# Attention stage: guest work placed by groups of exponentials, gate copied by VectorE and made with a tanh, division in eight pieces

**Profiler page.** The page is one execution under the profiler, slowest core; times in us unless marked ns, Lnnn a source line. Parts: engine busy times, 40 slices in busy tenths (PEclk is TensorE's granted clock), DMA queues, the critical chain, the costliest instruction groups (busy, mean ns, idle before and its releaser), DMA issues. The chain is left out here.

```text
span 1348.5 us, 16297 instructions
## 1 busy us (share of the span) xinstructions
PE 1086.2 (81%) x5850; PEld 384.9 (29%) x5850; DVE 815.1 (60%) x1141; ACT 955.5 (71%) x908; POOL 344.2 (26%) x230
## 2 busy tenths in 40 slices
PE   4647788777699985568997889888997888679996
PEld 3212333233344432212222212222221111134443
DVE  6679999999467747534753666345753300356664
ACT  4667656655388862167888877887878999558885
POOL 3026867668111103210330023100330000011110
PEclk9877999999799997779998999899998999879999
DMA  3001010000101100010101011010110111001112
GB/s 99 10 1 46 32 59 35 32 31 32 32 32 32 32 1 0 1 32 11 24 18 25 21 24 24 9 36 8 24 23 18 31 25 31 8 32 32 32 33 62
DMA packets 24208, 36.73 MB, mean 27 GB/s; under 512 B 7362, under 2 KB 11970, under 8 KB 24130
## 3 DMA queue, kind: packets, MB, share of 16 engines
q1 hardware_dynamic: 24130, 35.71, 9.8%
HBM read 16.82 MB, written 6.29 MB: 17 GB/s over the span
## 5 line engine op out<-in xcount | busy, mean ns | idle before, releaser
L1770 ACT ACTIVATE att_prob<-att_s_ps 128x1536 f32<-128x1536 f32 (+1 forms) x410 | 478.7, 1246 | 95.7 <-PE att_s_ps L1605 95.1
L1620 PE MATMUL att_o_ps<-att_prob,att_va 128*32 128x512 f32 x2048 | 281.9, 623 | 0.0
L1605 PE MATMUL att_s_ps<-att_q_st,att_k_st 32*128 32x512 f16 x1024 | 158.6, 395 | 55.9 <-ACT att_prob L1770 39.0
L734 POOL TENSOR_TENSOR scan_hc<-scan_state,scan_c_rep 128x1024 f32<-128x1024 f32 x64 | 152.5, 2400 | 69.1 <-DVE scan_state L691 68.9
L691 DVE TENSOR_TENSOR_SCAN scan_state<-scan_decay,scan_drive_ps 128x1024 f32<-128x1024 f32 x64 | 143.3, 2271 | 1.1 <-POOL scan_hc L734 1.1
L341 PE MATMUL scan_y_ps<-scan_hc,all_ident 128*128 128x512 f32 x256 | 127.6, 623 | 8.9 <-DVE scan_y_sb L710 6.5
L669 ACT ACTIVATE scan_c_rep<-scan_c_ps 128x1024 f32<-128x1024 f32 x64 | 65.4, 1022 | 83.6 <-PE scan_c_ps L341 83.5
L1605 PEld LDWEIGHTS att_s_ps<-att_q_st,att_k_st 32*128 32x128 f16 x1024 | 37.4, 91 | 285.9 <-ACT att_prob L1770 212.3
L1575 POOL TENSOR_TENSOR att_qm<-att_mem,att_q_sb 128x512 f32<-128x512 f32 x48 | 61.1, 1276 | 203.5 <-DVE att_mem L1878 184.6
L1057 DVE SCALAR_TENSOR_TENSOR ffn_hid_lo<-ffn_hid,ffn_share,ffn_hid_hi 128x1024 f16<-128x1024 f32 x64 | 81.9, 1283 | 49.3 <-ACT ffn_hid_hi L966 48.8
L684 DVE TENSOR_TENSOR scan_drive_ps<-scan_drive_ps,ssm_du_t 128x1024 f32<-128x1024 f32 x64 | 77.3, 1220 | 13.7 <-PE scan_drive_ps L341 13.6
(11 more groups left out here) (264 smaller groups left out, 1623.7 us busy)
## 6 DMA issues: line engine op xcount, KB each, us to landing
ffn_w_sel<-w_split SPq DMA_DIRECT2D x16, 512.0 KB, 3.2
w_split<-scan_w_parts SPq DMA_DIRECT2D x8, 512.0 KB, 2.9
att_q_st<-hv_part SPq DMA_DIRECT2D x64, 64.0 KB, 2.1
att_k_st<-hv_part SPq DMA_DIRECT2D x64, 64.0 KB, 2.1
ln_x_half<-in_x SPq DMA_DIRECT2D x8, 256.0 KB, 3.0
scan_w_raw<-in_w1e SPq DMA_DIRECT2D x8, 256.0 KB, 3.3
scan_w_raw<-in_w2e SPq DMA_DIRECT2D x8, 256.0 KB, 3.5
out<-store_out SPq DMA_DIRECT2D x8, 256.0 KB, 2.6
```

The lines of the kernel that those rows point to most:

```text
L734: pool.tensor_tensor(hc[:, n % 4, :], state[:, n % 2, :], c_rep[:, n % 4, :], ALU.mult).then_inc(weighed.sem, 1)
L1605: last = pe.matmul(s_ps[e % 2][:, k, :], k_st[rows, g % 2, kc * P:(kc + 1) * P], q_st[rows, g % 2, HALVES[half]], start=True, stop=True)
L1620: last = pe.matmul(o_ps[half][32 * j:32 * j + 32, :], va[:, g % 2, kc, j, :], prob[:, (GH * v + j) % RING, :], start=kc == 0, stop=kc == K ...
L1770: act.activation(prob[:, first % RING:first % RING + k, :], s_ps[e % 2][:, 0:k, :], ACT.Exp).then_inc(exped.sem, 1)
```

**Starting point.**

| | before |
|---|---|
| median of 3 runs | 1349.65 us |
| profiled execution, its own time | 1350.3 us |
| its span | 1348.5 us |
| PE busy | 1086.2 us (81%) |
| ACT busy | 955.5 us (71%) |
| DVE busy | 815.1 us (60%) |
| POOL busy | 344.2 us (26%) |
| mean granted TensorE clock | 0.926 |
| attention exponentials (L1770), 410 | 478.7 us busy, mean 1246 ns, 95.7 us idle before them |
| their first and last start | 584.8 us, 1165.2 us |

**Task.**

```python
sq, sk, sv = lin(x, Wsq, bsq), lin(x, Wsk, bsk), lin(x, Wsv, bsv)   # 16 heads of 8
g = exp(-softplus(lin(x, Wg, bg)))                                  # = sigmoid(-(x Wg + bg))
M[t] = g[t] * M[t-1] + k[t] (outer) v[t];  h[t] = q[t] . M[t]       # scan over time
Q, K = l2norm(lin(h, Wq, bq)), l2norm(lin(h, Wk, bk));  V = lin(x, Wv, bv)
out = softmax(Q K^T * softplus(temp)) V
x = x + lin(out, Wo, bo)
```

**Change tried.** Guests are numbered by the group e since the batch's first group instead of by the step u, on all four engines, and have new places. The gate's projection is copied from PSUM to SBUF by VectorE, which frees `b_ps`; ScalarE then works in place in SBUF with a tanh, and VectorE makes 0.5 + 0.5 tanh of it. The two reciprocals of each gate half are gone. The division works on eight pieces of 128 columns instead of four of 256.

```diff
-    DIVIDE_AT, PROJECT_AT = (5, 7, 9, 11), (12, 14)
-    TURN_X_AT, NORMAL_AT, TURN_Z_AT = (0, 6), (2, 8), (4, 10)
-    MAKE_AT = 11
+    PIECES = 8
+    DIVIDE_AT, PROJECT_AT = range(5, 5 + PIECES), (12, 14)
+    TURN_X_AT, NORMAL_AT, TURN_Z_AT = (0, 7), (3, 10), (5, 12)
+    MAKE_AT = range(14, 30, 2)
+    GATE_AT, OPEN_AT = (19, 27), (22, 30)
     UNITS = 2 * HD
-    OPEN_AT, INVERT_AT = (16, 19), ((17, 18), (22, 25))
-    SUM_AT = (34, 45)
-    PROJECT_QK_AT = (37, 40, 47, 48)
-    REDUCE_AT = (39, 42, 49, 50)
-    ROOT_AT, RECIPROCAL_AT, UNIT_AT, TURN_QK_AT = 53, 54, (55, 55, 56, 56), (56, 57, 58, 59)
+    UNIT_AT = tuple(31 + 5 * w // 2 for w in range(10)) + (57, 59, 63, 65, 69, 71)
+    SUM_AT = (55, 75)
+    PROJECT_QK_AT = (61, 67, 77, 79)
+    REDUCE_AT = (64, 70, 80, 82)
+    ROOT_AT, RECIPROCAL_AT, SCALE_AT, TURN_QK_AT = 83, 85, (86, 86, 87, 87), (88, 90, 92, 94)
...
-    def unit_at(u):
-        return [w for w in range(UNITS) if 20 + 3 * w // 2 == u]
+    OPENING = [group_of(GH * W * n) for n in range(B)]
+    def guest(e):
+        n = max(i for i in range(B) if OPENING[i] <= e)
+        return (n + 1, e - OPENING[n]) if n + 1 < B else (None, None)
...
# PE, make: each projection waits for the copy of the one before
-                    elif x == 2:
-                        pe.wait_ge(gated.sem, gated.at(n - 1, h))
                     else:
-                        pe.wait_ge(copied.sem, copied.at(n - 1, {4: 2, 1: 0, 3: 1, 5: 3, 7: 4}[p]))
+                        pe.wait_ge(copied.sem, copied.at(n - 1, p - 1))
...
# ACT, gate
-                    act.wait_ge(made.sem, made.at(n - 1, 4 * h + 1))
-                    act.activation(g_sb[:, HALVES[h]], b_ps[:, :], ACT.Exp, bias=t.col("bg"),
-                                   scale=1.0 / WS).then_inc(gated.sem, 1)
+                    act.wait_ge(copied.sem, copied.at(n - 1, 4 * h + 1))
+                    act.activation(g_sb[:, HALVES[h]], g_sb[:, HALVES[h]], ACT.Tanh, bias=t.bg_half[:, 0:1],
+                                   scale=-0.5 / WS).then_inc(gated.sem, 1)
...
# DVE
-                    cols = slice(k * 256, (k + 1) * 256)
+                    cols = slice(k * T // PIECES, (k + 1) * T // PIECES)
...
+                    elif x == 1:
+                        dve.tensor_copy(g_sb[:, HALVES[h]], b_ps[:, :]).then_inc(copied.sem, 1)
...
-                    dve.tensor_scalar(g_sb[:, HALVES[h]], g_sb[:, HALVES[h]], 1.0, None, ALU.add).then_inc(opened.sem, 1)
-
-                def invert_gate(n, h, k):
-                    dve.wait_ge(opened.sem, opened.at(n - 1, h))
-                    cols = slice(h * HALF + k * 256, h * HALF + (k + 1) * 256)
-                    dve.reciprocal(g_sb[:, cols], g_sb[:, cols]).then_inc(gate_made.sem, 1)
+                    dve.tensor_scalar(g_sb[:, HALVES[h]], g_sb[:, HALVES[h]], 0.5, 0.5, ALU.mult,
+                                      ALU.add).then_inc(opened.sem, 1)
```

More of the change, by code:

```diff
@@ L130, in load_constants @@
     t.head_sum = whole.sb("head_sum", [P, 2, 2 * H])
-    t.bg_neg = whole.sb("bg_neg", [P, 1])
+    t.bg_neg, t.bg_half = whole.sb("bg_neg", [P, 1]), whole.sb("bg_half", [P, 1])
     t.bsk_small = whole.sb("bsk_small", [P, 1])
@@ L194, in _ @@
                 dve.tensor_scalar(t.bg_neg[:, :], t.col("bg"), -1.0, None, ALU.mult)
+                dve.tensor_scalar(t.bg_half[:, :], t.col("bg"), -0.5, None, ALU.mult)
                 dve.tensor_scalar(t.bsk_small[:, :], t.col("bsk"), 1.0 / WS, None, ALU.mult)
@@ L1506, in closes @@
         return (tiles_of(e)[-1] + 1) // GH > tiles_of(e)[0] // GH
-    def guest(v):
-        n, u = divmod(v, W)
-        return (n + 1, u) if n + 1 < B else (None, None)
-    def unit_at(u):
-        return [w for w in range(UNITS) if 20 + 3 * w // 2 == u]
+    OPENING = [group_of(GH * W * n) for n in range(B)]
+    def guest(e):
+        n = max(i for i in range(B) if OPENING[i] <= e)
+        return (n + 1, e - OPENING[n]) if n + 1 < B else (None, None)
     with Stage(nc, "att") as q:
@@ L1538, in attention @@
         moved, last_moved = q.sem("moved"), q.sem("last_moved")
-        inverted, normed = q.count("inverted", 4), q.count("normed", 4)
+        inverted, normed = q.count("inverted", PIECES), q.count("normed", PIECES)
         projected, added = q.count("projected", 2), q.count("added", 2)
@@ L1544, in attention @@
         z_turned, z_copied, z_rest = q.count("z_turned", 2), q.count("z_copied", 2), q.count("z_rest", 2)
-        made, copied, gated = q.count("made", 8), q.count("copied", 6), q.count("gated", 2)
-        opened, gate_made = q.count("opened", 2), q.count("gate_made", 4)
+        made, copied, gated = q.count("made", 8), q.count("copied", 8), q.count("gated", 2)
+        opened = q.count("opened", 2)
         v_made, kv_done, scanned, weighed = (q.count(n, UNITS) for n in ("v_made", "kv_done", "scanned", "weighed"))
@@ L1571, in weigh @@
                     if m == 0:
-                        pool.wait_ge(copied.sem, copied.at(n - 1, 3 * h + 1))
+                        pool.wait_ge(copied.sem, copied.at(n - 1, 4 * h + 2))
                         if h:
@@ L1582, in square @@
                                        ALU.mult).then_inc(squared.sem, 1)
[L1584 to L1591, removed]
+                for e in range(GROUPS):
+                    n, x = guest(e)
+                    if x in TURN_X_AT:
+                        deviation(n, TURN_X_AT.index(x))
+                    if x in UNIT_AT:
+                        weigh(n, UNIT_AT.index(x))
+                    if x in PROJECT_QK_AT:
+                        square(n, PROJECT_QK_AT.index(x))
             @block.tensor
@@ L1624, in project @@
                 def project(i, h):
-                    pe.wait_ge(normed.sem, normed.at(i, 2 * h + 1))
+                    pe.wait_ge(normed.sem, normed.at(i, PIECES // 2 * (h + 1) - 1))
                     if h:
@@ L1676, in key_value @@
                     if w == 0:
-                        pe.wait_ge(copied.sem, copied.at(n - 1, 5))
+                        pe.wait_ge(copied.sem, copied.at(n - 1, 7))
                     else:
@@ L1717, in turn_qk, with entertain @@
                     last.then_inc(qk_turned.sem, 1)
[L1719 to L1733, removed]
+                def entertain(n, x):
+                    if x in TURN_X_AT:
+                        turn_x(n, TURN_X_AT.index(x))
+                    if x in TURN_Z_AT:
+                        turn_z(n, TURN_Z_AT.index(x))
+                    if x in MAKE_AT:
+                        make(n, MAKE_AT.index(x))
+                    if x in UNIT_AT:
+                        key_value(n, UNIT_AT.index(x))
+                    if x in SUM_AT:
+                        add_heads(n, SUM_AT.index(x))
+                    if x in PROJECT_QK_AT:
+                        project_qk(n, PROJECT_QK_AT.index(x))
+                    if x in TURN_QK_AT:
+                        turn_qk(n, TURN_QK_AT.index(x))
                 done = 0
@@ L1745, in _ @@
                             project(v // W - 1, PROJECT_AT.index(v % W))
-                        n, u = guest(v)
+                    if e < GROUPS:
+                        n, x = guest(e)
                         if n:
-                            entertain(n, u)
+                            entertain(n, x)
                 for h in range(2):
@@ L1771, in _ @@
                                    ACT.Exp).then_inc(exped.sem, 1)
[L1772 to L1777, removed]
+                    n, x = guest(e)
+                    if x in GATE_AT:
+                        gate(n, GATE_AT.index(x))
+                    if x == ROOT_AT:
+                        root(n)
             @block.vector
@@ L1801, in divide @@
                 def divide(i, k):
-                    cols = slice(k * 256, (k + 1) * 256)
+                    cols = slice(k * T // PIECES, (k + 1) * T // PIECES)
                     if k == 0:
                         dve.wait_ge(moved, (i + 1) * G * MOVES)
-                    if k == 2:
+                    if k == PIECES // 2:
                         dve.wait_ge(last_moved, (i + 1) * MOVES)
@@ L1841, in take @@
                     h, x = divmod(p, 4)
-                    if x == 1:
-                        return
                     dve.wait_ge(made.sem, made.at(n - 1, p))
@@ L1872, in scan @@
                     if m == 0:
-                        dve.wait_ge(gate_made.sem, gate_made.at(n - 1, 2 * h + 1))
+                        dve.wait_ge(opened.sem, opened.at(n - 1, h))
                     dve.wait_ge(kv_done.sem, kv_done.at(n - 1, w))
@@ L1924, in take_qk @@
                                       ALU.subtract).then_inc(lo_done.sem, 1)
[L1926 to L1949, removed]
@@ new lines, in entertain @@
+                def entertain(n, x):
+                    if x in TURN_X_AT:
+                        statistics(n, TURN_X_AT.index(x))
+                    if x in NORMAL_AT:
+                        normalise(n, NORMAL_AT.index(x))
```

(40 more changed lines are left out.)

**Outcome.** The kernel now needs 3.2% less time.

The changed kernel takes 1308.59 us (median of 4 runs, 1302.97 to 1310.35) against 1351.96 us for the kernel before (4 runs, 1346.37 to 1355.12). The ratio is 0.9676, 95% interval 0.963 to 0.9723: 43 us faster, where 19 were forecast. (With the fourth run the median of the kernel before moved from 1349.65 to 1351.96 us.)

A forecast was written before the change was run, and what follows sets the result against it. ScalarE's attention exponentials were taken to set the pace while TensorE has scores ready. Terms of -13 - 9 + 3 = -19 us took 1349.65 to about 1331 us, 8 times in 10 between 1314 and 1345.

The forecast's parts named there:

- ScalarE is the pace-setter: Attention stage: ScalarE's exponentials set the pace while scores are ready; it idles 93.0 us in the first three quarters.
- The waits for the gate: Attention projections: TensorE's 9.1 us of waits in six places for the gate's exponential should end, about 7 us.
- the stretch of projections: Windows from 760 to 790: ScalarE busy about 8.2 of 10 us, 13 us less in three batches, gate's 7 included.
- the forecast's 4.3 us: Saving per batch expected in the three windows from 760 to 790, with projections two groups apart and shorter divisions.
- Spreading the scan units: Sixteen unit guests per batch over slightly more groups, never two in one place: may give 3 us a batch, 9 more.
- The wait for the stacked keys: At each batch start, 12.6 us in all, claimed to stay.
- The closer layernorm steps: Layernorm guests, two groups from normalising to turning: may lose about 1 us a batch, 3 us.
- The tanh costs nothing more: Gate on ScalarE: the tanh replaces an exponential of the same size, no change.
- the way to the other side: Closer layernorm and transposes make TensorE wait, clock falls 1.00 to 0.83, tanh brings 1.28 us table loads: about 1358 us.
- The removed gate reciprocals: VectorE's reciprocals for the gate, removed by the change, were claimed to lie off the path.

**Why the prediction was wrong.**

The forecast was 1331 us (1314 to 1345), 19 us faster; the kernel took 1308.59 us, 43 faster. The direction held, the size missed the range.

**The main cause of the 43 us is the new placement of the guests, the pieces of work that prepare the next batch: they now stand at least two groups of exponentials apart.** Put on top of the new gate, the placement alone shortened the three batches with guests from 451.0 to 418.0 us, 33 of the 45.2 us by which they became shorter, and the whole kernel from 1339.92 to 1304.99 us. In the old places 31 guests stood one group behind another, and TensorE, which takes its matmuls in order, met them before VectorE had copied the shared PSUM tile out. With the new gate there is a wait at each of the 31, 19.7 us in all; in the kernel before these waits were 18.9 us, and in the kernel after there are none. About half of the 33 us is this hand-over of the tile, shown by making the copies short (below). Moved into neighbouring pairs, with everything else as in the new kernel, the same guests cost 21.7 us of those batches and 14.3 us of the whole time. The new gate gave 12.1 us alone, the eight pieces nothing (418.0 us with four, 417.9 with eight).

The Trainium skill, "TensorE: Matmul & The Clock Gate", section "Part 2: What happens when you issue a matmul", says that matmuls stay in program order and that only weight loads are pulled ahead. The trace agrees: with the old gate in the new places TensorE stood idle for 1.83 us in front of the guest's matmul at 763.38, and the scores came behind it, at 764.13.

Point by point:

- *ScalarE is the pace-setter as long as scores are ready; what can be won is its idle time.* Right: that idle time fell by 42.9 us, and the measured time by 43.
- *The waits for the gate, 9.1 us, are worth about 7 us.* Right in mechanism, too small: the new gate alone gave 12.1 us of the three batches, and putting the old one back into the new kernel cost 13.3. The waits themselves were 9.1 and 11.2 us.
- *In the stretch of projections ScalarE would be busy about 8.2 of 10 us, 13 us less in three batches.* Measured 8.2 to 8.8, and 19.5 us less over groups 14 to 30 of the batches (counted from a batch's first), of which the gate alone gave 10.3. Part of the miss is arithmetic: the 20.4 us of work in the three windows take 24.9 us at 8.2 of 10, which is 5.1 us less per batch, about 15 in three; the forecast's 4.3 us are about the busy time added, not the time saved.
- *Spreading the scan units over slightly more groups, never two in one place, gives 9 us.* This is the step that failed: the spreading was priced by the room it adds, for the units alone, with VectorE's hand-over of the tile at nothing. No step held two of TensorE's guests before either; what the old steps had were neighbours one group apart. The forecast named only TensorE's 9.1 us for the gate, while the waits of TensorE before have eleven rows for VectorE's copies, 18.9 us together, all gone afterwards. The stretch of the units alone (groups 31 to 53) gave 4.5 us, and the next one, which the last units share with the sums and the first query and key projections, 11.5. The batch's end, with the transposed queries and keys, gave 10.6 us, and the forecast had nothing for it.
- *The wait for the stacked keys stays.* It did not at the starts of the later batches: 5.5 us became 0.4. Only the one at the very start of the attention, 9.2 us, stayed. These 5.1 us lie at the turn from one batch to the next, and the forecast had them at nothing. The transposes of queries and keys now stand at groups 88 to 94, one to three groups earlier. That they are earlier seems to count here more than that they are further apart: with them in neighbouring pairs, the last one still at group 94, the wait was 0.5 us.
- *The closer layernorm steps cost 3 us.* They cost 0.8 us.
- *The tanh costs nothing more*, with a table load at each switch and a falling clock as the way to the other side. It cost nearly nothing: 712 ns each against 682 for the exponential and no table load, and the clock granted to TensorE over the three batches did not fall either (0.96 before, 0.97 after). The loads before the attention exponentials are 4 in both kernels, the first and three behind the square roots. The Trainium skill, "ScalarE: Activation LUTs", section "Table sets: the hidden batching unit", puts exp and tanh in one set; the trace agrees.
- *The removed gate reciprocals lie off the path.* Consistent: VectorE has 15.0 us less work in the three batches with the new gate alone, and TensorE's waits for VectorE did not fall (18.9 and 19.7 us).

How the placement acts was split by making VectorE's copies short, 64 of 512 columns. In the old places that removed most of the waits for VectorE (19.7 to 4.0 us) and 19.3 us of time, in the new places 3.3 us. So 16.0 of the placement's 33 us are the hand-over of the tile. The other 17.1 us remain with short copies. By TensorE's time in the two traces, 6.7 of them are waits still left in the old places (4.0 for VectorE, 2.7 for keys), 3.9 are a shorter busy time (397.0 to 393.2), and 5.1 are waits of TensorE for exponentials (25.7 to 20.6); the remaining 1.4 us are in no row of the view. The waits for exponentials can be read as load: TensorE first has a guest, value products and scores close together and lets ScalarE run dry, and later cannot run more than the two score buffers ahead. No run took that load away by itself, so this part is argued from the sums, not shown. Nor is it shown that distance is all of it: the neighbouring pairs cost 0.3 us in the projections' stretch, where the old places cost 9.0 us and also held the projections in fewer groups.

**What to carry to other kernels.**

When work for another stage is threaded into an in-order engine through one buffer, the distance between two such pieces should cover the whole round: the matmuls, and the copy out by the other engine in its own order. Place the pieces by the unit in which the bottleneck really advances, here a group of exponentials, so that no two become neighbours, and price it by adding up every wait in front of those pieces, not the largest row only. Here even that sum, 18.9 us, was less than the 33 us that the placement gave. What the bottleneck engine does for them should read a copy, not the shared buffer.

**What the runs showed of the hardware.**

- Taking the gate's waits away gave more than their own length: with the new gate alone, 9.1 us of waits gone gave 12.1 us, and the busy time of the same matmuls fell from 403.5 to 399.6 us.
- TensorE waited for VectorE in front of each of the 31 guests that stood one group behind another (0.4 to 1.3 us each, with the new gate alone), and in front of none that stood two or more behind. With the neighbouring pairs put into the new kernel it waited at 19 of 48.
- The granted clock was 0.92 before, over 764.67 to 785.73, where TensorE was busy 17.33 of 21.06 us, and 1.00 after in the same guests' stretch, where it was busy throughout:

```profile
764.67:785.73 21.06, 17.33 (x122) 4.53 (x120) 6.67 (x10) 13.31 (x12) 0.00 (x0) 0.92 0.02 4
```
```profile
752.65:766.65 14.00, 14.00 (x105) 3.57 (x104) 5.71 (x11) 12.22 (x11) 0.00 (x0) 1.00 0.02 3
```

- A load of ScalarE's table took 1.283 us each time, in the attention 4 times before exponentials and 3 times before square roots, in both kernels. The Trainium skill, "ScalarE: Activation LUTs", section "What ACT_TABLE_LOAD costs", gives about 1283 ns for the load, which the traces bear out, and about 2.66 us for a switch with its drain. In the trace of the kernel after a switch took the load alone, and the measured 1.3 us decide:

```profile
699.51 1.28 ACT L1764 ACT_TABLE_LOAD   x1
700.81 0.42 ACT L1764 ACTIVATE att_rn<-att_ss 128x256 f32<-128x256 f32 x1
701.24 1.28 ACT L1771 ACT_TABLE_LOAD   x1
702.53 2.37 ACT L1771 ACTIVATE att_prob<-att_s_ps 128x1536 f32<-128x1536 f32 x2
```
